# Mixture blocks: token numbers per slot from dispatch, and a combine that moves a chunk's one-hot past stationary rows

**Profiler page.** One profiled execution on the slowest core, in us unless ns is written; L12 is line 12 of the kernel. 1 busy time (PEld: TensorE's weight loads), 2 busy tenths in 40 slices (PEclk: granted clock), 3 DMA queues, 4 the chain that ended last, 5 costly groups with the idle time before them and its releaser, 6 DMA issues. The chain is left out here.

```text
span 1630.6 us, 25431 instructions
## 1 busy us (share of the span) xinstructions
PE 1321.3 (81%) x8424; PEld 633.8 (39%) x8429; DVE 1093.0 (67%) x2022; ACT 839.3 (51%) x1770; POOL 275.3 (17%) x460
## 2 busy tenths in 40 slices
PE   5999746899999999999999976999945658566665
PEld 2667524122222222222222244677734454334535
DVE  6444376899999999999999644444456555215753
ACT  5222135288888888888888835332216122111612
POOL 0714442121012002200000000702451000000000
PEclk9999968599999999999999997999986879658678
DMA  7111122011111111222221009301120000000001
GB/s 231 51 29 52 55 55 30 10 23 25 25 25 25 24 25 25 26 26 26 26 26 18 5 4 267 95 3 33 52 78 7 5 4 7 0 0 2 1 11 53
DMA packets 50910, 60.53 MB, mean 37 GB/s; under 512 B 10928, under 2 KB 39312, under 8 KB 49520
## 3 DMA queue, kind: packets, MB, share of 16 engines
q1 hardware_dynamic: 46400, 50.09, 14.7%
q0 software_dynamic: 4352, 8.99, 1.7%
q10 hardware_dynamic: 48, 0.04, 0.0%
HBM read 32.01 MB, written 16.40 MB: 30 GB/s over the span
## 5 line engine op out<-in xcount | busy, mean ns | idle before, releaser
L1393 DVE TENSOR_REDUCE at_negm<-at_ps_s 128x1 f32<-128x1024 f32 x512 | 605.7, 1220 | 29.0 <-PE at_ps_s L1475 22.0
L1458 ACT ACTIVATE at_pT<-at_ps_p 128x512 f32<-128x512 f32 x1024 | 537.9, 602 | 94.4 <-PE at_ps_p L1488 90.3
L1475 PE MATMUL at_ps_s<-a_KT,a_QT 48*128 48x512 bf16 x1024 | 345.1, 396 | 5.7 <-DVE at_negm L1393 3.0
L1488 PE MATMUL at_ps_p<-a_QT,a_KT 50*128 50x512 bf16 x1024 | 319.5, 385 | 30.9 <-ACT at_pT L1458 24.9
L1509 PE MATMUL at_ps_o<-at_pT,a_vx 128*9 128x512 f32 x2048 | 268.4, 596 | 5.6 <-ACT at_oT L1446 5.6
L1488 PEld LDWEIGHTS at_ps_p<-a_QT,a_KT 50*128 50x128 bf16 x1024 | 76.9, 94 | 356.8 <-ACT at_pT L1458 326.7
L1475 PEld LDWEIGHTS at_ps_s<-a_KT,a_QT 48*128 48x128 bf16 x1024 | 75.2, 94 | 89.0 <-DVE at_negm L1393 70.7
L1362 POOL TENSOR_TENSOR at_mp<-at_negm,g_zero 128x16 bf16<-128x16 f32 x32 | 6.9, 215 | 583.4 <-DVE at_negm L1393 433.8
L2392 DVE RECIPROCAL sc_sq<-sc_sq 128x128 f32<-128x128 f32 (+11 forms) x27 | 20.3, 751 | 74.6 <-ACT sc_sq L2362 74.6
L1509 PEld LDWEIGHTS at_ps_o<-at_pT,a_vx 128*9 128x9 f32 x2048 | 31.4, 88 | 64.9 <-issue 55.6
L919 DVE TENSOR_TENSOR fax_gu<-fax_ps_b,fax_sg 128x352 f32<-128x352 f32 x36 | 18.9, 524 | 50.7 <-ACT fax_sg L895 50.7
(11 more groups left out here) (463 smaller groups left out, 2195.1 us busy)
## 6 DMA issues: line engine op xcount, KB each, us to landing
g_xwgu<-xwgu SPq DMA_DIRECT2D x4, 1536.0 KB
Hs<-fill SPq DMA_DIRECT2D x2, 2600.0 KB, 10.6
a_QT<-a_parts SPq DMA_DIRECT2D x64, 48.0 KB
a_KT<-a_parts SPq DMA_DIRECT2D x64, 48.0 KB
g_xwd<-xwd SPq DMA_DIRECT2D x4, 768.0 KB
g_w<-w SPq DMA_DIRECT2D x2, 1232.0 KB, 14.5
fa_hs<-Hs SPq DMA_DIRECT2D x18, 130.0 KB, 2.1
fb_hs<-Hs SPq DMA_DIRECT2D x18, 130.0 KB, 2.1
```

Of the source, the lines that this page charges most:

```text
L1393: nc.vector.tensor_reduce(out=negm[:, u, at:at + 1], in_=ps_s[:, h, :], axis=AX.X, op=ALU.max, negate=True).then_inc(s_mx, 1)
L1458: nc.scalar.activation(pT[:, (PT_ * i + s) % 3 * 4 + n, :], ps_p[:, k % SLOTS, :], ACT.Exp, scale=SCALE).then_inc(s_e, 1)
L1475: mm = nc.tensor.matmul(ps_s[:, h, half * CW:(half + 1) * CW], QT[r, i % RING, t * P:(t + 1) * P], KT[r, i % RING, half * CW:(half + 1) * ...
L1488: nc.tensor.matmul(ps_p[:, k % SLOTS, :], KT[r, i % RING, s * P:(s + 1) * P], QT[r, i % RING, half * CW:(half + 1) * CW], start=True, stop ...
```

**Old kernel.**

| what | us |
|---|---|
| median of 3 runs | 1641.63 (1636.22 to 1642.6) |
| the profiled execution's own time | 1632.34 |
| its span | 1630.6 |
| TensorE matmul busy in the span | 1321.3 (81%) |
| VectorE busy in the span | 1093.0 (67%) |
| second block, 1551 to 1585 (dispatch, start of experts): TensorE busy | 20.12 of 34 |
| second block, 1598 to 1621 (combine): TensorE busy | 20.73 of 23 |

**Computes.**

```python
logits = (x @ gate_w.T).astype(jnp.float32)
probs = jax.nn.softmax(logits, axis=-1)
topk_p, topk_i = jax.lax.top_k(probs, TOP_K)               # 8 of 64 experts
topk_p = topk_p / jnp.sum(topk_p, axis=-1, keepdims=True)
flat_e = topk_i.reshape(-1)
pos = ...                                                  # place of the token in its expert's queue
dispatch = zeros((64, 32, H)).at[flat_e, pos].set(x_rep, mode='drop')
g = jax.nn.silu(jnp.einsum('ech,eih->eci', dispatch, w_gate))
u = jnp.einsum('ech,eih->eci', dispatch, w_up)
y = jnp.einsum('eci,ehi->ech', g * u, w_down)
valid = pos < CAPACITY                                     # 32 slots in each expert
y_tok = y[flat_e, jnp.minimum(pos, CAPACITY - 1)]
w = topk_p.reshape(-1) * valid
out = (y_tok * w[:, None]).reshape(T, TOP_K, H).sum(axis=1)
...
x = x + 0.5 * out
```

**Patch.** Dispatch gets a fourth part in `wp`, which holds token numbers instead of weights (`p + 1` and `128 * tile`), so the short matmuls also yield, for each slot, the number of its token in the chunk (`key`). Its inputs are read in place instead of by DMA, the clear of `XT` moves to GpSimd in route, the first tile's one-hot comes in quarters, and the last tile's sums are ordered by quarter with the weight sums ahead. Combine compares `key` with 1..512 to get the transposed one-hot of a whole chunk for one slot tile, moves it past stationary `y`, and transposes the four sums.

```diff
@@ route
+        @block.sync
+        def _(sp):
+            sp.dma_start(S["span"][:, :], S["W"]["span"]).then_inc(s_kc, 16)
+            sp.dma_start(kcol[:, :, :], S["W"]["kcol"]).then_inc(s_kc, 16)
+            sp.wait_ge(s_kc, 32)
         def _(pool):
+            nc.gpsimd.memset(S["XT"][:, :], 0.0)
+            pool.wait_ge(s_kc, 32)
+            nc.gpsimd.tensor_tensor(out=S["wp"][:, 3], in0=kcol[:, :, :], in1=zeros_like(K, kcol[:, :, :]), op=ALU.add)
@@ dispatch
-                sp.dma_start(hc[:, :, :], H[:, ds(c * CT, CT), :]).then_inc(s_h, 16)
-                sp.dma_start(wc[:, :, :], wt[:, ds(c * CT, CT), :]).then_inc(s_h, 16)
...
-            nc.vector.memset(XT[:, :], 0.0).then_inc(s_z, 1)
...
+                places(0, 0, EX // 4)
+                places(0, EX // 4, EX // 2)
+                dve.wait_ge(s_hp, c * 2 + 1)
+                nc.vector.tensor_tensor(out=r[:, :, :], in0=chunk, in1=hp[:, 0], op=ALU.subtract).then_inc(s_r, 1)
+                places(0, EX // 2, 3 * EX // 4)
+                places(0, 3 * EX // 4, EX)
+                dve.wait_ge(s_hp, c * 2 + 2)
+                nc.vector.tensor_tensor(out=hp[:, 2], in0=r[:, :, :], in1=hp[:, 1], op=ALU.subtract).then_inc(s_r, 1)
...
+                nc.vector.tensor_reduce(out=S["key"][:, ds(c, 1), :].rearrange("p o s -> p (o s)"),
+                                        in_=ps_w[:, :, :, NP:NP + 2].rearrange("p t s k -> p s t k"),
+                                        axis=AX.XY, op=ALU.add).then_inc(s_xa, 1)
...
+                for q in range(4):
+                    dve.wait_ge(s_x, c * 4 + q + 1)
+                    nc.vector.tensor_tensor(out=XT[:, q * CW:(q + 1) * CW], in0=ps_x[:, q, :],
+                                            in1=XT[:, q * CW:(q + 1) * CW], op=ALU.add).then_inc(s_xa, 1)
...
+                slots(CT - 1).then_inc(s_wd, 1)
+                for q in range(4):
+                    for a in range(3):
+                        last = part(CT - 1, a, q)
+                    last.then_inc(s_x, 1)
@@ combine, VectorE
+                for k in range(ST):
+                    dve.wait_ge(s_f, c * ST + k + 1)
+                    nc.vector.tensor_scalar(out=ohT[:, k % 4, :], in0=span[:, :], scalar1=kc[:, k:k + 1], scalar2=None,
+                                            op0=ALU.is_equal).then_inc(s_e, 1)
+                dve.wait_ge(s_t, c + 1)
+                xc = X[:, ds(c * CT, CT), :]
+                nc.vector.scalar_tensor_tensor(out=xc, in0=ps_t[:, :, :], scalar=0.5, in1=xc, op0=ALU.mult,
                                                op1=ALU.add).then_inc(s_x, 1)
@@ combine, ScalarE
+                act.wait_ge(s_f, c * ST + ST + 4)
+                act.wait_ge(s_x, c + 1)
+                nc.scalar.activation(oT[:, :], ps_o[:, :], ACT.Copy).then_inc(s_o, 1)
@@ combine, TensorE
-                tr(c * CT, 0)
+                for k in range(ST):
+                    pe.wait_ge(s_e, c * ST + k + 1)
+                    nc.tensor.matmul(ps_o[:, :], ysb[:, k, :], ohT[:, k % 4, :], start=(k == 0), stop=(k == ST - 1)
+                                     ).then_inc(s_f, 1)
+                pe.wait_ge(s_o, c + 1)
                 for j in range(CT):
-                    if j + 1 < CT:
-                        tr(c * CT + j + 1, (j + 1) % 2)
-                    sums(c * CT + j, j % 2)
+                    last = nc.tensor.transpose(ps_t[:, j, :], oT[:, j * P:(j + 1) * P], K["ident"][:, :])
+                last.then_inc(s_t, 1)
```

More of the change, by code:

```diff
@@ L1610, in stage_route @@
         cnt = m.sb("cnt", [P, 1])
+        kcol = m.sb("kcol", [P, CT, EX])
+        s_kc = m.sem("s_kc")
         ps_tr = m.ps("ps_tr", [P, 2, CW])
@@ L1799, in stage_dispatch @@
 def stage_dispatch(nc, sems, tag, K, S):
-    pos, wt, H, XT, w_slot = S["pos"], S["wt"], S["H"], S["XT"], S["w_slot"]
-    NP = 3 * P // CAP
+    pos, wt, H, XT, w_slot, wp = S["pos"], S["wt"], S["H"], S["XT"], S["w_slot"], S["wp"]
+    NP, NK = 3 * P // CAP, 4 * P // CAP
+    OHS = CT + 3
     st = ExitStack()
@@ L1807, in stage_dispatch @@
         m = Pool_(nc, st, sems, tag)
-        hc = m.sb("hc", [P, CT, D])
         hp = m.sb("hp", [P, 3, CT, D], BF16)
         r = m.sb("r", [P, CT, D])
-        wc = m.sb("wc", [P, CT, EX])
-        wp = m.sb("wp", [P, 3, CT, EX], BF16)
         wr = m.sb("wr", [P, 2, CT, EX])
@@ L1818, in stage_dispatch @@
         ps_x = m.ps("ps_x", [P, 4, CW])
-        ps_w = m.ps("ps_w", [P, CT, CW // 2])
-        s_h = m.sem("s_h")
+        ps_w = m.ps("ps_w", [P, CT, ST, NK])
         s_hp = m.sem("s_hp")
@@ L1825, in stage_dispatch @@
         s_t = m.sem("s_t")
+        s_x = m.sem("s_x")
+        s_wd = m.sem("s_wd")
         s_xa = m.sem("s_xa")
@@ L1842, in _ @@
             with act.Fori(0, n) as c:
-                act.wait_ge(s_h, c * 32 + 32)
-                nc.scalar.activation(hp[:, 0], hc[:, :, :], ACT.Copy).then_inc(s_hp, 1)
+                act.wait_ge(s_xa, c * 6 + 6)
+                nc.scalar.activation(hp[:, 0], H[:, ds(c * CT, CT), :], ACT.Copy).then_inc(s_hp, 1)
                 act.wait_ge(s_r, c * 2 + 1)
@@ L1849, in _ @@
         def _(dve):
-            m.seed(s_xa, 5)
+            m.seed(s_xa, 6)
             m.seed(s_t, 2)
             nc.vector.memset(w_slot[:, :], 0.0).then_inc(s_z, 1)
-            nc.vector.memset(XT[:, :], 0.0).then_inc(s_z, 1)
             n = dve.value_load(S["nact"][0:1, 0:1], min_val=1, max_val=CHUNKS)
@@ L1858, in wstep @@
                     dve.wait_ge(s_w, c * 5 + k)
-                for j in range(CT):
-                    dve.wait_ge(s_t, c * CT + j + 1)
[L1861 to L1887, removed]
+                def places(j, lo, hi):
+                    row = pos[:, ds(c * CT + j, 1), lo:hi].rearrange("p o e -> p (o e)")
+                    nc.vector.tensor_tensor(out=oh[:, j % 2, lo:hi], in0=bcast(row, 2, CAP),
+                                            in1=bcast(K["iota"][:, :], 1, hi - lo), op=ALU.is_equal).then_inc(s_oh, 1)
@@ new lines, in _ @@
+                chunk = H[:, ds(c * CT, CT), :]
+                weights = wt[:, ds(c * CT, CT), :]
+                dve.wait_ge(s_t, c * CT + 1)
+                places(0, 0, EX // 4)
[5 more added lines that the diff above has]
+                dve.wait_ge(s_hp, c * 2 + 2)
@@ new lines, in _ @@
+                nc.vector.tensor_tensor(out=hp[:, 2], in0=r[:, :, :], in1=hp[:, 1], op=ALU.subtract).then_inc(s_r, 1)
+                wstep(1, nc.vector.tensor_copy(wp[:, 0], weights))
+                wstep(2, nc.vector.tensor_tensor(out=wr[:, 0], in0=weights, in1=wp[:, 0], op=ALU.subtract))
+                wstep(3, nc.vector.tensor_copy(wp[:, 1], wr[:, 0]))
+                wstep(4, nc.vector.tensor_tensor(out=wr[:, 1], in0=wr[:, 0], in1=wp[:, 1], op=ALU.subtract))
+                wstep(5, nc.vector.tensor_copy(wp[:, 2], wr[:, 1]))
@@ L1888, in _ @@
+                for j in range(1, CT):
+                    dve.wait_ge(s_t, c * CT + j + 1)
+                    places(j, 0, EX)
+                dve.wait_ge(s_z, 1)
+                dve.wait_ge(s_xa, c * 6 + 6)
+                dve.wait_ge(s_wd, c + 1)
+                nc.vector.tensor_tensor(out=wo[:, :, :, :], in0=ps_w[:, :, :, 0:NP],
                                         in1=bcast(bcast(K["own"][:, :], 1, ST), 1, CT), op=ALU.mult).then_inc(s_ws, 1)
+                nc.vector.tensor_reduce(out=S["key"][:, ds(c, 1), :].rearrange("p o s -> p (o s)"),
+                                        in_=ps_w[:, :, :, NP:NP + 2].rearrange("p t s k -> p s t k"),
+                                        axis=AX.XY, op=ALU.add).then_inc(s_xa, 1)
@@ L1896, in _ @@
                                         ).then_inc(s_xa, 1)
+                for q in range(4):
+                    dve.wait_ge(s_x, c * 4 + q + 1)
+                    nc.vector.tensor_tensor(out=XT[:, q * CW:(q + 1) * CW], in0=ps_x[:, q, :],
+                                            in1=XT[:, q * CW:(q + 1) * CW], op=ALU.add).then_inc(s_xa, 1)
+                dve.wait_ge(s_t, c * CT + CT + 2)
         @block.tensor
@@ L1901, in _, with part @@
             with pe.Fori(0, n) as c:
[L1902 to L1905, removed]
+                def part(j, a, q):
                     flat = oh[:, j % 2].rearrange("p e c -> p (e c)")
+                    return nc.tensor.matmul(ps_x[:, q, :], hp[:, a, j], flat[:, q * CW:(q + 1) * CW],
+                                            start=(j == 0 and a == 0), stop=(j == CT - 1 and a == 2))
@@ new lines, in slots @@
+                def slots(j):
+                    flat = oh[:, j % 2].rearrange("p e c -> p (e c)")
+                    for k in range(ST):
+                        last = nc.tensor.matmul(ps_w[:, j, k, :].rearrange("p (a e) -> p a e", a=4),
+                                                flat[:, k * P:(k + 1) * P], wp[:, :, j, k * 4:k * 4 + 4],
+                                                start=True, stop=True)
+                    return last
+                pe.wait_ge(s_xa, c * 6 + 6)
```

(90 more changed lines are left out.)

**Outcome.** The edit saved 1.2% of the run time.

The changed kernel took a median of 1615.78 us (1611.16 to 1625.65, 4 runs), and the kernel before 1640.58 us (1636.22 to 1642.6, 4 runs) beside it. The ratio is 0.9877 with a 95% interval from 0.9851 to 0.9904, so about 20 us of 1640 are gone (1640.58 x 0.0123; 16 to 24 by the interval; the medians lie 24.8 apart). The profiled execution took 1611.16 us, the fastest of the four, with a span of 1609.4 us.

What follows compares the result with a forecast made beforehand. Dispatch and combine were both taken to lie on the path, once per block; 2 x (5.5 + 4.8), about 20.6 us, off 1641.6 gave 1621 us, range 1612 to 1630.

Steps and rivals of the forecast that it cites:

- Combine: Combine stage, per block: no big transposes, TensorE starts near 1596.6, stage ends near 1615 against 1620.4, 5.5 us saved.
- 14 + 2.3: Combine's sums: an estimate of 14 us with fewer loads, plus 2.3 us for a half-speed start.
- Dispatch: Dispatch stage, per block: clear off VectorE's path, TensorE starts near 1553 not 1559.61, weight chain beside last matmuls, 4.8 us saved.
- VectorE's one-hots and weight splitting set the pace: In dispatch after TensorE's start: these VectorE operations set the pace, with the last slot sums near 1567.5.
- the GpSimd clear hides under routing: In route: the clear moved to GpSimd, like the number loads, hides under routing; no cost given.
- The way to slower: Combine's sums at low clock: 16 products of 2.07 us take 33 us, total about 1656 us; slower by over 0.5%: 0.02.

**Why the prediction was mostly right, and where it was not.**

The kernel was forecast at 1621 us, 20.6 us less, in a range of 1612 to 1630, and took 1615.78, about 20 us less by the ratio 0.9877. The main cause is that TensorE no longer waits at the head of combine for one-hots that are built, transposed and copied, nor in dispatch for the clear, the whole first one-hot and the weight chain at the end; both stages run twice. With the new combine alone the kernel saved about 13 us (ratio 0.992), with the new dispatch alone about 10 us (ratio 0.9937).

That the total fits so closely is in part luck. In the profiled execution, dispatch and combine together were 22.6 us shorter where 20.6 were forecast, and the experts 4.3 us, where the forecast had nothing; against that, route was 2.2 us longer, the scan 2.8 and the code ahead of the blocks 0.8, and the forecast had none of these either.

**Combine: right in mechanism, near in size.** The forecast said that TensorE would start at once, since no one-hot has to be transposed and copied, that the sums would move as many columns as before, and that 5.5 us a block would be saved. Measured were 4.7 us in the second block and 5.8 in the first; in the second block of four other kernels with the same combine it was 5.8 to 6.0. From the stage's first operation to the first sum it took 7.3 us before and 1.7 after; the sums took 16.86 us in the second block against a forecast of 14 + 2.3; copy, transposes and add took 2.28 us against 2.2. That it is the missing head and not the 512-wide operand was shown by moving the one-hot in pieces of 128 columns: the sums took 16.11 us and not 15.70 in the first block, 17.46 and not 16.86 in the second.

**Dispatch: right in kind, and its size varies.** The forecast said that TensorE would start near 6.6 us earlier, that the clear would leave the path and that the weight chain would hide beside the last sums, for 4.8 us a block. In the first profile the stage was 5.6 and 6.5 us shorter; in other executions of the same dispatch code it took up to 22.7 us, 4 to 5 us less than before. The forecast also had VectorE's one-hots and weight splitting set the pace. That holds up to the second token tile only: in the second block VectorE then waited 1.18 us for TensorE before the fourth one-hot, so that TensorE set the pace, and its clock the length of the stage. The difference is whether TensorE's granted clock has risen from its lower level by the first products of the second token tile (twelve in 2.75 us, or only six in 2.72). With the weight chain put back behind the adds, dispatch grew by 2.7 us, so the tail is about half of it. That the old transfers cost nothing was shown as well: with the inputs read in place but the old order kept, TensorE started 8.15 us into the stage, as before (8.14).

**The step that failed: "the GpSimd clear hides under routing".** It does not hide in the second block. While the clear ran, VectorE's scaling took 1.74 us for 0.18 and the reciprocal 1.37 for 0.35, and route's first result came 1.04 us later (2.06 against 1.02). The whole stage lost more: it took 35.8 us in all five kernels profiled with the early clear, 34.2 before and 34.2 with the new combine alone, which has the loads but not the clear there. With the clear held back until route's first result was written, scaling and reciprocal took 0.18 and 0.35 us again with the loads unchanged, and the stage 33.8 us. The part of the 1.6 us that the late result does not account for goes with TensorE's granted clock, which rose 17.6 us into the stage and not 14.3; that the late start caused this is likely but not shown by itself. The Trainium skill, "SBUF — State Buffer", section "Who interferes with whom", states that VectorE in its two-port mode and GpSimd share a pair of ports, and that whoever issues first holds it for the whole instruction while the other blocks fully. The trace agrees: the clear started 0.15 us ahead of the scaling, and the scaling ended 0.09 us after the clear (1508.63 against 1508.54); in which mode the scaling ran, no row shows.

**What the forecast left out: the experts.** Their code is not touched, but TensorE now idles 2.66 us ahead of them and not 5.2. Their first 64 products took 2.81 us in both blocks of the first profile, where 5.09 and 5.12 us stood before, and 4.48 to 4.49 in six blocks of other runs with the same idle time. With ten idle-filling products in dispatch and 0.50 us of idling they took 2.81 in both blocks of one execution; with the weight chain put back and 5.4 us of idling, 5.01 and 5.35. So the experts' stage gains 0.3 to 2.3 us a block; whether filling the idle time makes the whole kernel faster was not measured. The Trainium skill, "TensorE: Matmul & The Clock Gate", section "What's actually happening", says that the moment of the change varies from run to run of one kernel; the trace agrees, with 2.81 and 4.49 us for the same products after the same 2.66 us, in kernels whose dispatch and experts are the same code.

**The way to slower** was that TensorE keeps its low clock through all the sums, for 1656 us. It did not: the sums ran at the lower level (1.2 GHz, granted clock 0.50) for the first 5.8 us in the second block, to 1585.9, with 0.85 us for an instruction, then at the higher (0.43 us each). Its price was too high as well: even at the lower level a product in this stream took 1.7 us (two instructions), and not the 2.07 us of the single product in the scan that the forecast used.

**What stays open.** The scan between the two blocks, which is unchanged, took 188.7 us in the first profile of the changed kernel and 185.9 before; it took 185.0 and 185.1 with either half of the change alone, and 186.2 to 188.8 in the other runs. A lower granted clock accompanies the longer ones (0.90 against 0.99 in the stretch from 40 to 60 us after its start, with the new dispatch and combine against the old dispatch and the new combine). What sets it was not tried, and it takes 2.8 us of the gain in that execution.

**What to carry to other kernels.**

When a stage builds an operand, transposes it and copies it, ask for the data in the other form from the stage before: here one more column group in an existing matmul and sixteen comparisons replaced 64 transposes, eight copies and four one-hots per chunk, and the gain was the wait ahead of the first product, not the width of the products. Order the tail of a stage so that what can run beside TensorE runs there, and read the idle bracket of the next stage's first product: it can price the clock too. Work moved to GpSimd is free only if VectorE has nothing on the path in the same microseconds; one wait that places it is enough.

**What the runs showed of the hardware.**

- A GpSimd memset of 128 x 2048 f32 (1.80 us) held up a VectorE tensor_scalar issued 0.15 us after it for nearly all of its length (1.74 us in place of 0.18), while VectorE's memsets ahead of it kept their 0.06 and 0.11 us.
- After one and the same idle time of 2.66 us, the same 64 f32 products of 192 columns took 2.81 us in two blocks and 4.48 to 4.49 in six; after 0.50 us 2.81 in both blocks of one execution.
- An f32 product of 512 columns takes two instructions of 0.43 us each at the higher clock level and 0.85 at the lower; four times 128 columns cost 16.11 us where 512 cost 15.70, with the same sixteen stationary tiles (17.46 and 16.86 in the second block).
